# Area attention with a layer norm on one core: the reciprocal root at a step's boundary, the rescaling one step later, all output projections in the next turn

**Profiler page.** One profiled execution on the slowest core, in us unless ns is written; L12 is line 12 of the kernel. 1 busy time (PEld: TensorE's weight loads), 2 busy tenths in 40 slices (PEclk: granted clock), 3 DMA queues, 4 the chain that ended last, 5 costly groups with the idle time before them and its releaser, 6 DMA issues.

```text
span 4303.6 us, 62248 instructions
## 1 busy us (share of the span) xinstructions
PE 4157.5 (97%) x23200; PEld 2370.6 (55%) x23200; DVE 3262.8 (76%) x3333; ACT 2710.2 (63%) x4899; POOL 3672.2 (85%) x1609
## 2 busy tenths in 40 slices
PE   7999999999999999999999999999999999999996
PEld 5555555555555555555555555555555555555552
DVE  6777777777777777777777777777787777777772
ACT  3666666666666666666666666666666666666663
POOL 3988888888889888888888898888888888988885
PEclk8999999999999999999999999999999999999997
DMA  5324323333233243233332332432433323323321
GB/s 165 79 70 99 66 74 94 83 81 94 64 92 94 70 99 70 70 94 90 88 85 63 88 94 70 99 70 70 109 78 88 88 60 86 94 70 98 70 60 40
DMA packets 173196, 356.56 MB, mean 83 GB/s; under 512 B 32992, under 2 KB 72032, under 8 KB 172896
## 3 DMA queue, kind: packets, MB, share of 16 engines
q1 hardware_dynamic: 172896, 352.58, 33.2%
HBM read 77.21 MB, written 38.27 MB: 27 GB/s over the span
## 4 chain that ended last, share of the span: by engine, by line
PE 70%; DVE 16%; issue 5%; ACT 5%; POOL 2%; DMA 1%; SPq 0%; POOLq 0%; ACTq 0%
PE ps_s L658 19%; PE ps_m L673 18%; PE ps_o L686 17%; DVE row_neg L627 7%; PE ps_x L749 7%; PE ps_x L730 5%; ACT probs L504 5%; POOL sums L425 2%; DVE y L611 2%; DVE y L608 2%; DVE x_lo L603 1%; DVE parts L541 1%; PE ps_x L738 1%; PE ps_x L760 1%; DVE inv_sum L572 1%
## 5 line engine op out<-in xcount | busy, mean ns | idle before, releaser
L425 POOL TENSOR_TENSOR sums<-sums,probs 128x1024 f32<-128x1024 f32 x1280 | 3005.7, 2387 | 5.2 <-ACT probs L504 5.2
L504 ACT ACTIVATE probs<-ps_s 128x512 f32<-128x512 f32 x4096 | 2291.8, 598 | 1101.5 <-PE ps_s L658 1092.6
L627 DVE TENSOR_REDUCE row_neg<-ps_m 128x1 f32<-128x1024 f32 x2048 | 2432.8, 1213 | 606.5 <-PE ps_m L673 603.1
L658 PE MATMUL ps_s<-q_stack,k_stack 98*128 98x512 f32 x4096 | 1567.9, 438 | 26.9 <-ACT probs L504 14.8
L673 PE MATMUL ps_m<-k_stack,q_stack 96*128 96x512 f32 x4096 | 1150.9, 399 | 17.1 <-DVE row_neg L627 10.4
L425 POOL TENSOR_TENSOR sums<-probs 128x1024 f32<-128x1024 f32 x256 | 607.2, 2391 | 584.7 <-ACT probs L504 584.7
L658 PEld LDWEIGHTS ps_s<-q_stack,k_stack 98*128 98x128 f32 x4096 | 738.0, 189 | 623.9 <-ACT probs L504 321.8
L686 PE MATMUL ps_o<-probs,v 128*32 128x512 f32 x8192 | 989.1, 601 | 0.0
L673 PEld LDWEIGHTS ps_m<-k_stack,q_stack 96*128 96x128 f32 x4096 | 768.0, 190 | 222.5 <-DVE row_neg L627 68.0
L686 PEld LDWEIGHTS ps_o<-probs,v 128*32 128x32 f32 x8192 | 214.2, 109 | 452.4 <-issue 429.6
L730 PE MATMUL ps_x<-attn,wo 128*128 128x512 f32 x512 | 261.4, 613 | 3.5 <-DVE attn L576 2.7
(11 more groups left out here) (88 smaller groups left out, 2164.3 us busy)
## 6 DMA issues: line engine op xcount, KB each, us to landing
q_stack<-parts SPq DMA_DIRECT2D x256, 256.0 KB, 4.1
k_stack<-parts SPq DMA_DIRECT2D x256, 256.0 KB, 4.4
scratch<-in_x SPq DMA_DIRECT2D x32, 1024.0 KB, 7.1
q_stack<-parts SPq DMA_DIRECT2D x256, 128.0 KB, 4.5
k_stack<-parts SPq DMA_DIRECT2D x256, 128.0 KB, 4.0
y<-in_x SPq DMA_DIRECT2D x32, 1024.0 KB, 4.9
scratch<-stat_q SPq DMA_DIRECT2D x256, 128.0 KB, 2.7
out_y<-y SPq DMA_DIRECT2D x32, 1024.0 KB, 4.2
```

The source lines that it names most:

```text
L425: pool.tensor_tensor(acc, first, probs[:, u % PRING, cols], ALU.add).then_inc(summed, 1)
L504: act.activation(probs[:, u % PRING, j * HALF:(j + 1) * HALF], ps_s[:, j % 2, :], ACT.Exp, scale=SCALE).then_inc(exp_done, 1)
L627: dve.tensor_reduce(row_neg[:, step % 2, c:c + 1], ps_m[:, c % 2, :], mybir.AxisListType.X, ALU.max, negate=True).then_inc(chunk_maxed, 1)
L658: pe.matmul(ps_s[:, j % 2, :], k_stack[0:ROWS, s // 2, j, t * P:(t + 1) * P], q_stack[0:ROWS, s // 2, s % 2, j, :], start=True, stop=True) ...
```

**Starting point.**

| | before |
|---|---|
| time, median of 3 runs | 4304.29 us |
| profiled execution, its own time | 4305.46 us |
| its span in the profile | 4303.6 us |
| granted TensorE clock, mean | 0.988 |
| busy TensorE / VectorE / ScalarE / GpSimd | 97% / 76% / 63% / 85% |
| chain that ended last | TensorE 70%, VectorE 16%, issue 5%, ScalarE 5%, GpSimd 2% |

**Reference program.**

```python
qkv = jnp.einsum('balc,adc->bald', xa, W_in) + b_in[None, :, None, :]
q, k, v = jnp.split(qkv, 3, axis=-1)            # then reshaped to (b, A, L, NH, dh)
scores = jnp.einsum('balhd,bamhd->bahlm', q * dh ** -0.5, k)
attn = jax.nn.softmax(scores, axis=-1)
o = jnp.einsum('bahlm,bamhd->balhd', attn, v).reshape(b, A, L, c)
o = jnp.einsum('balc,adc->bald', o, W_out) + b_out[None, :, None, :]
y = o + xa
mu = jnp.mean(y, axis=-1, keepdims=True)
var = jnp.mean((y - mu) ** 2, axis=-1, keepdims=True)
y = (y - mu) * jax.lax.rsqrt(var + EPS) * gamma + beta
```

**Change tried.** The output projections of the first half of the queries (`outproj` 0 and 1) move from slots 26 and 29 of the pair's own turn to slots 1 and 3 of the next; the v and qk projections move to the places that come free. The root goes from the third pair of additions in step 1 to the head of step 2, the rescaling and the affine from slots 16 to 17 to slots 24 to 25. In the first turn the last four qk projections come after the transposition of the row maxima. In the last turn, which has no pair of its own, fills use four banks. SyncE's order of transfers follows.

```diff
 FILL = [
-    (1, START, "rowsum", 3, LAST), (1, END, "v", (0, 2), NEXT), (2, END, "outproj", 2, LAST),
-    (3, END, "v", (2, 1), NEXT), (5, START, "maxrow", 1, CUR), (5, END, "outproj", 3, LAST),
+    (1, START, "rowsum", 3, LAST), (1, END, "outproj", 0, LAST), (2, END, "outproj", 2, LAST),
+    (3, END, "outproj", 1, LAST), (5, START, "maxrow", 1, CUR), (5, END, "outproj", 3, LAST),
     (6, END, "mean", 0, LAST), (7, END, "qk", 0, NEXT), (9, START, "rowsum", 0, CUR),
-    (9, END, "qk", 1, NEXT), (10, END, "var", 0, LAST), (11, END, "v", (3, 1), NEXT),
+    (9, END, "qk", 1, NEXT), (10, END, "var", 0, LAST), (11, END, "v", (0, 2), NEXT),
     (13, START, "maxrow", 2, CUR), (13, END, "qk", 2, NEXT), (15, END, "qk", 3, NEXT),
-    (17, START, "rowsum", 1, CUR), (17, END, "v", (4, 2), NEXT), (19, END, "v", (6, 1), NEXT),
-    (21, START, "maxrow", 3, CUR), (21, END, "qk", 4, NEXT), (23, END, "qk", 5, NEXT),
-    (25, START, "rowsum", 2, CUR), (25, END, "qk", 6, NEXT), (26, END, "outproj", 0, CUR),
-    (27, END, "v", (7, 1), NEXT), (29, START, "maxrow", 0, NEXT), (29, END, "outproj", 1, CUR),
-    (31, END, "qk", 7, NEXT),
+    (17, START, "rowsum", 1, CUR), (17, END, "v", (2, 2), NEXT), (19, END, "v", (4, 1), NEXT),
+    (21, START, "maxrow", 3, CUR), (21, END, "v", (5, 2), NEXT), (23, END, "qk", 4, NEXT),
+    (25, START, "rowsum", 2, CUR), (25, END, "qk", 5, NEXT), (27, END, "v", (7, 1), NEXT),
+    (29, START, "maxrow", 0, NEXT), (29, END, "qk", 6, NEXT), (31, END, "qk", 7, NEXT),
 ]
 FIRST = [
...
-    (9, END, "bias", 0, NEXT), (22, END, "qk", 4, NEXT), (23, END, "qk", 5, NEXT), (25, END, "qk", 6, NEXT),
-    (26, END, "qk", 7, NEXT), (29, START, "maxrow", 0, NEXT),
+    (9, END, "bias", 0, NEXT), (29, START, "maxrow", 0, NEXT), (29, END, "qk", 4, NEXT), (29, END, "qk", 5, NEXT),
+    (30, END, "qk", 6, NEXT), (30, END, "qk", 7, NEXT),
 ]
...
-ROOT, SPREAD = 3, (13, 1)
-RESCALE, AFFINE = {(16, 2): (0,), (17, 0): (1,)}, {(17, 0): (0,), (17, 4): (1,)}
+SPREAD = (18, 0)
+RESCALE, AFFINE = {(24, 2): (0,), (25, 0): (1,)}, {(25, 0): (0,), (25, 4): (1,)}
...
         def x_bank(turn, n):
-            return (ps_x[:, :], ps_s[:, 0, :], ps_s[:, 1, :], ps_o[:, :])[n % 4] if turn.edge(-1) else ps_x[:, :]
+            if turn.edge(-1):
+                return (ps_x[:, :], ps_s[:, 0, :], ps_s[:, 1, :], ps_o[:, :])[n % 4]
+            if turn.edge(PAIRS):
+                return (ps_x[:, :], ps_m[:, 0, 0:HALF], ps_m[:, 0, HALF:TOKENS], ps_m[:, 1, 0:HALF])[n % 4]
+            return ps_x[:, :]
...
-                if LAST in has:
-                    sp.wait_ge(rstd_spread, p)
-                    spread_stat()
...
-                    for j in range(GH):
+                    for j in range(GH // 2):
+                        build_stack(0, j)
+                if LAST in has:
+                    sp.wait_ge(rstd_spread, p)
+                    spread_stat()
+                if NEXT in has:
+                    for j in range(GH // 2, GH):
                         build_stack(0, j)
...
-                pool.tensor_tensor(var_col[:, :], stat_t[:, 0:QUARTER:32], eps[:, :], ALU.add).then_inc(var_made, 1)
+                pool.tensor_tensor(var_col[:, :], stat_v[:, 0:QUARTER:32], eps[:, :], ALU.add).then_inc(var_made, 1)
...
+                    if LAST in turn.has and s == 2:
+                        root(turn)
                     for o in range(2 * ADDS):
...
-                        if LAST in turn.has and s == 1 and o == 2 * (ROOT - 1):
-                            root(turn)
```

More of the change, by code:

```diff
@@ L171, in build @@
         stat_t = sb("stat_t", [P, HALF])
+        stat_v = sb("stat_v", [P, QUARTER])
         inv_col = sb("inv_col", [P, HALF // 32])
@@ L364, in emit @@
                     load_crows(turn, 3)
[L365 to L372, removed]
                 if LAST in has and p + 2 < PAIRS:
@@ L378, in emit @@
                     load_x(2)
+                if LAST in has:
+                    sp.wait_ge(y_final, CT * p)
+                    sp.dma_start(out[p - 1].rearrange("t p n -> p t n"), y[:, :, :]).then_inc(out_stored, 16)
                 if NEXT in has:
                     load_crows(turn, 0)
+                if CUR in has:
+                    if LAST in has:
+                        sp.wait_ge(out_stored, 16 * p)
+                    sp.wait_ge(wo_loaded, 32 * (area + 1))
+                    sp.dma_start(y[:, :, :], x[p].rearrange("t p n -> p t n")).then_inc(res_loaded, 16)
             for p in range(-1, PAIRS + 1):
@@ L469, in others @@
                         act.wait_ge(x_filled, turn.filled(kind, i) + 1)
-                        act.activation(stat_q[:, :], ps_x[:, 0:QUARTER], ACT.Copy).then_inc(x_freed, 1)
+                        act.activation(stat_q[:, :], x_bank(turn, turn.filled(kind, i))[:, 0:QUARTER], ACT.Copy).then_inc(x_freed, 1)
                 if place == 2 and u > 0:
@@ L549, in projected @@
                         t = y[:, m, half * HALF:(half + 1) * HALF]
-                        dve.scalar_tensor_tensor(out=t, in0=ps_x[:, :], scalar=bias[:, m:m + 1], in1=t,
+                        dve.scalar_tensor_tensor(out=t, in0=x_bank(turn, n), scalar=bias[:, m:m + 1], in1=t,
                                                  op0=ALU.add, op1=ALU.add).then_inc(x_freed, 1)
@@ L566, in row_sums @@
                         dve.wait_ge(x_filled, n + 1)
-                        dve.transpose(stat_t[:, :], ps_x[:, :]).then_inc(x_freed, 1)
+                        dve.transpose(stat_t[:, :], x_bank(turn, n)).then_inc(x_freed, 1)
                         dve.wait_ge(x_freed, n + 1)
@@ L583, in variance @@
                         dve.wait_ge(x_filled, turn.filled(kind, i) + 1)
-                        dve.transpose(stat_t[:, 0:QUARTER], ps_x[:, 0:QUARTER]).then_inc(x_freed, 1)
+                        dve.transpose(stat_v[:, :], x_bank(turn, turn.filled(kind, i))[:, 0:QUARTER]).then_inc(x_freed, 1)
                 if (u, place) == SPREAD:
@@ L698, in fill @@
                 if part == 0:
-                    if not turn.edge(-1):
+                    if turn.edge(PAIRS) and kind == "outproj":
+                        pe.wait_ge(x_freed, n - 3)
+                    elif not turn.edge(-1):
                         pe.wait_ge(x_freed, n)
```

**Effect.** Run time went down by 1.7%.

The kernel takes 4233.47 us (median of four runs, 4232.68 to 4233.85) against 4305.53 us before (median of four): 72 us or 1.7% less, ratio 0.9833 with a 95% interval of 0.9817 to 0.9848. The forecast was 4282 us, in a range of 4256 to 4306.

A forecast was written before the change was run, and what follows sets the result against it. TensorE was taken to bound the steady turn of 130.6 us. Minus 1.28 plus about 0.5 made 0.75 us less per turn, 23 us over 30 turns, with the ends cancelling: 4282 us, range 4256 to 4306.

The forecast's parts named there:

- The root's term: Slot 17: TensorE's row-sum matmuls wait 1.28 us for GpSimd; moving the 1.88 us root out of step 1 removes that.
- fit into GpSimd's gap at the boundary: Boundary before step 2: GpSimd idles 3.47 us waiting for exponentials, so the root fits there.
- 0.65 us moves along: Rescale from slot 17 to 25: GpSimd's later start, 3.42 against 2.76 us, moves 0.65 us along and saves nothing.
- About 0.5: Step 3 falls below GpSimd's need (28.2 us of additions plus 2.76 and 0.65); about 0.5 us per turn returns as waiting.
- Step 3 was to lose 2.2 us: Moved projections: step 3 loses about 2.2 us of TensorE, step 0 gains 1.5 and step 1 gains 0.7.
- per turn 0.75 us less, over 30 turns 23 us less: Steady turns: minus 1.28 plus about 0.5 gives 0.75 us less each, 23 us less over 30 turns.
- the projections only change steps: All steps: moved projections (output 1.91 us, pair of v tiles 1.44 us) only shift TensorE work between steps.
- The ends were taken to cancel: First turn's shorter row of maxima may save 3 us; last turn's two more output projections cost about 4; these cancel.
- The way in which the forecast could have come out slower: Slots 1 to 4: two extra evictions delay VectorE, TensorE waits about 1.5 us more per turn; about 4326 us; slower 0.15.

The follow-up runs named there:

- the new table alone: Kernel before with only the change's fill table (FILL), root left in step 1 and rescaling at slots 16 and 17; 4281.67 us, ratio 0.9941.

**Why the prediction was right in its direction and too small.**

The main cause of the measured gain is the reciprocal root on GpSimd, which stood among step 1's additions and made the row sums late for TensorE. With the root alone put back there the changed kernel's span was 37.5 us longer (4269.6 against 4232.1 us). With the root's power replaced by a multiplication, and nothing else changed, the old kernel was 49.5 us faster, and its steady turn took the same 129.18 us as that of the changed kernel. The second cause is a wait for weights at three turns, 19.0 us, which the prediction did not have.

- **The root's term, minus 1.28 us per turn, was right.** It was read from the pause of TensorE before the matmuls over the sums at slot 17, which went from 1.27 us on average to nothing. Making the root cheap in the old kernel gave 1.42 us per turn, and taking it out of step 1 as the last of the changes gave 1.17 in that step. That it would fit into GpSimd's gap at the boundary was right too: it takes 1.9 us there, and 1.61 us of the gap are left.
- **"0.65 us moves along" with the rescaling was right.** With it at slot 17 or at slot 25 step 1 and step 2 trade 0.66 us and the turn stays at 130.33 us. What the new table does for it is to make the place possible: no output projection of a pair now runs in its own turn, so the residual that they read can be loaded after the pair before has been rescaled and stored.
- **"About 0.5" given back as waiting was right in its mechanism and, by luck, in its size.** Step 3 was to lose 2.2 us of TensorE's work and fall below what GpSimd needs. With the new table alone step 3 stopped at 31.03 us and TensorE waited 0.58 us on average for its sums, at slot 1 of the next turn, where it had not waited before; in the changed kernel the waits at slots 25 and 1 are 0.57 us together, against 0.13. The 0.5 does not follow from the terms named for it: step 3's 32.3 less 2.2 is 30.1 us, and 28.2, 2.76 and 0.65 add up to 31.6, so by them 1.5 would be given back. But the 0.65 went to step 2, and TensorE's busy time in step 3 fell by 1.9 with the table alone, not by 2.2.
- **The step that failed is the sum "per turn 0.75 us less, over 30 turns 23 us less", in two places of about the same size.** First, it took every turn for the steady one. Three turns begin a new area. In them TensorE stood 3.7 to 4.8 us at slot 1, where the first v projection needs the new weights, and then ran at a mean granted clock of 0.51 to 0.61 for 5.5 us; they took 136.6 to 137.3 us. The new table puts output projections, with weights already there, into slots 1 to 3, and the first use of new weights at slot 7; all three turns then take 129.2 us, and beyond what every turn gains that is 19.0 us. With those loads left out of the old kernel it was 22.8 us faster, and its three turns took 130.6 us. A row for this was in the old kernel's list of waits ahead of the forecast, which read one turn closely (us in total, times, longest):

```profile
PE ps_x L760 <- DMA bqk<-in_b_qk: 13.2, 3, 4.8
```

- **Second, it held that only the waits for sums change: "the projections only change steps" put all else of a turn at nothing.** All waits for sums fell from 1.40 to 0.57 us per turn, 0.83 and so about the forecast's 0.75, but the turn gained 1.42 us: 20 us more over 30 turns. The other 0.6 us are TensorE's smaller pauses, 0.85 us before and 0.54 after, and its busy time, 128.35 and 128.07 us. With the new table alone the small pauses had already gone down to 0.55 us, and the turn was 0.27 us shorter although the waits for sums had grown by 0.11. Why the busy time falls with the same matmuls stays open.
- **The ends were taken to cancel and gave 9.9 us.** The start gave 3.3 us, as forecast: turn 0 begins at 69.2 and 69.6 us in the two traces with the new first turn, and at 72.6 to 74.1 in the four with the old one. Turn 0 gave another 2.0, of which the new table alone gives 1.1. The last turn was to cost 4 us for two more output projections, about twice 1.91 us, and instead ended 4.6 us earlier. With the new table in the otherwise old kernel, which has one bank for these fills, it took 173.0 us from the first addition of turn 31 to the end, against 167.4 in the old kernel and 162.8 in the new. So the dearer end that was feared is what the table brings alone. In the changed kernel two things outweigh it: step 1 of turn 31, without the root, takes 30.9 us in place of 33.4 (with the root alone put back it takes 32.8); and the stretch of the output projections is 3.0 us shorter, though there are four projections in place of two.

The 20 us, the 19.0 and the 9.9 make up the 49 us between the forecast's 23 and the measured 72.

First the old, then the new kernel's last output projections (timeline of TensorE), each with its stretch (length, busy time, granted clock after it):

```profile
4267.00 3.75 PE L730 MATMUL ps_x<-attn,wo 128*128 128x512 f32 x4 [2.69 <-DVE attn L576]
4271.59 3.78 PE L730 MATMUL ps_x<-attn,wo 128*128 128x512 f32 x4 [0.84 <-DVE y L550]
```

```profile
4267.00:4271.00 4.00, 3.75 (x4) 1.14 (x4) 0.21 (x1) 0.00 (x0) 0.00 (x0) 0.50 0.02 4
```

```profile
4195.72 1.98 PE L740 MATMUL ps_m<-attn,wo 128*128 128x512 f32 x4
4198.48 1.95 PE L740 MATMUL ps_m<-attn,wo 128*128 128x512 f32 x4 [0.78 <-DVE attn L584]
4200.27 1.88 PE L740 MATMUL ps_x<-attn,wo 128*128 128x512 f32 x4
4201.98 1.88 PE L740 MATMUL ps_m<-attn,wo 128*128 128x512 f32 x4
```

```profile
4200.50:4204.00 3.50, 3.36 (x8) 1.14 (x6) 1.57 (x3) 0.00 (x0) 0.00 (x0) 1.00 0.00 0
```

From the matmuls over the sums to the mean's it is 13.0 us in the old kernel (4263.24 to 4276.22) and 10.0 in the new (4194.72 to 4204.71). In the old kernel the matmuls over the sums still ran at a granted clock of 1.00, and behind a pause of 2.69 us both projections ran at 0.50, in 3.75 and 3.78 us; in the new one the first follows the sums at once, the longest pause is 0.78 us, and all four take under 2 us at 1.00. The Trainium skill, "TensorE: Matmul & The Clock Gate", section "What's actually happening", says that "the default state is throttled, and activity releases the throttle"; the rows agree, with 0.50 (1.2 GHz) behind the pause of 2.69 us and 1.00 (2.4 GHz) where the longest was 0.78. The pause just before does not settle it alone: with the new table and one bank the first projection came only 0.84 us after the matmuls over the sums, which themselves stood behind a pause of 2.81 us, and it took 3.42 us at 0.56.

With one bank TensorE waited 0.84 us before each of the four projections, three times for VectorE to read the one before, and the stretch took 14.7 us. With the four banks it is 10.0 us, also with the root put back. The banks were not tried apart from the later rescaling and the order of transfers. Nor are the 3.0 us gained over the old kernel a firm number: without the reload of weights, and with the root's power a multiplication, the old kernel's code for this stretch took 11.7 and 11.0 us in place of 13.0, with projections between 1.98 and 3.78 us.

The way in which the forecast could have come out slower, TensorE waiting 1.5 us per turn longer for the row maxima because VectorE meets two more evictions in slots 1 to 4, did not happen. Over the whole kernel TensorE's matmuls for the maxima waited 10.4 us for VectorE before and 8.3 after (lists of waits, before and after):

```profile
PE ps_m L673 <- DVE row_neg L627: 10.4, 18, 4.3
```

```profile
PE ps_m L681 <- DVE row_neg L635: 8.3, 40, 0.9
```

**What to carry to other kernels.**

A short operation on an engine that is not the busiest one (here 1.9 us on GpSimd, busy 85% against TensorE's 97%) can still sit on the path, if that engine's work is a chain whose end another engine waits for; put it into the gap where that engine waits itself. A kernel that repeats a turn is to be cut into all its turns before one is taken for typical: here three turns of 32 held a quarter of the gain beyond what every turn gained. Where a pause lets TensorE's granted clock fall, the pause costs more than its length (4.6 us cost about 6.3 here), and a price read from such a place (3.75 us for an output projection) is too high for work that follows without one (1.9 us).

**What the runs showed of the hardware.**

VectorE's rescaling, a product of two SBUF operands, waited for GpSimd's additions. In a steady turn of the kernel before, the first of the two took 3.01 us and the second 1.21: the first began at 1181.62 us, and a string of eight GpSimd additions without a gap, 18.80 us from 1164.73 us on, ran until 1183.53. VectorE's two products:

```profile
1181.62 4.14 DVE L611 TENSOR_TENSOR y<-y,scratch 128x1024 f32<-128x1024 f32 x2
```

In turn 31 of the new kernel it began at 4146.93 us during an addition that was followed by six more without a gap, and took 16.0 us. From the timeline of that turn, VectorE's two products and then GpSimd's six additions:

```profile
4146.93 17.14 DVE L619 TENSOR_TENSOR y<-y,scratch 128x1024 f32<-128x1024 f32 x2
```

```profile
4147.87 13.98 POOL L433 TENSOR_TENSOR sums<-sums,probs 128x1024 f32<-128x1024 f32 x6
```

The additions end at 4161.85 us, and the first of the two products ends 1.1 us later, at 4162.93; in the steady turn above it ended at 1184.63, also 1.1 us after the additions. The Trainium skill, "SBUF — State Buffer", section "SBUF: two separate sides", says that a VectorE instruction with two SBUF inputs and a GpSimd instruction that reads SBUF take a shared pair of ports as a lock, for a whole instruction. The rows agree that it waits, and go further: VectorE did not get in between additions that followed each other.
